# Two-layer attention and expert kernel: layer 0's routing and output scaling on POOL, a new order of the start

## The chip, the cores and the metric

The kernel runs on one core of one Trainium2 chip. Its engines work side by side, each on its own list of instructions, and wait for each other through semaphores: PE (TensorE, matrix products and transposes), DVE (VectorE), ACT (ScalarE), POOL (GpSimd) and SP (SyncE, which here only issues transfers). The metric is the device time of one execution in microseconds, as the median of repeated runs.

## The reference

Input is x of 4 batches with 1024 tokens of 128 numbers, all in float32. Two layers follow each other, each adding attention and experts to x.

```python
# layer 0, attention (16 heads of 8), on the layer-normalised x
q, k, v = xn @ Wq.T + bq, xn @ Wk.T + bk, xn @ Wv.T + bv      # q also times 8 ** -0.5
out = softmax(q k.T over keys) @ v;  x + out @ Wo.T + bo
# layer 0, experts (8 experts, 2 per token)
logits = xn @ Wg.T + bg;  the 2 largest probabilities, normalised, weigh
a = silu(gate) * up, with gate, up = split(xn @ w1e.T);  sum of weight * (a @ w2e.T)
# layer 1: attention over head dimensions with normalised weights, then 8 experts, 2 per token,
# gelu(x @ w1e.T + b1e) @ w2e.T + b2e
```

In the kernel, layer 0's attention and its choice of experts both start from the same normalised x, so the routing of layer 0 can run beside its attention.

## The kernel before, in words

**Start.** SP loads x in four transfers, one per batch, then layer 0's four matrices and its expert weights (L327 to L334); ACT issues the loads of layer 1's matrices and of the small tensors (L598). POOL makes constants and fills buffers (L471 to L500). PE waits for all weights, turns layer 0's matrices and the 24 tiles of expert weights in seven groups (L831 to L846), and ACT copies each group from PSUM. DVE first does the small work: biases, the split of a bias into three bf16 parts, and the squares and scaling of layer 1's matrices, with a root on ACT in between (L1225 to L1248). Then for each batch DVE normalises x (L1355), PE turns it and multiplies it by the query, key, value and router matrices, ACT and DVE copy the results, and DVE and POOL split queries and keys into three bf16 parts each (L1374, L526). SP stores the parts and loads them back in the layout of units (L351).

**Attention of layer 0.** A unit is four heads and half of the queries of a batch: eight units z per batch, 32 in all, numbered y. For each unit PE forms every score twice. First come the maxima: 32 blocks of 128 queries by 512 keys, in a ring of three PSUM banks, and DVE reduces each block to its row maximum (L1399). POOL negates the maximum in three bf16 parts (L531), PE turns it (L904), ACT copies it and SP stores it into the operand of the second pass (L388), so that the scores come out with the maximum taken off. Second, PE forms these scores, keys by queries (L959), also in a ring of three banks; ACT takes the exponential (L692); and PE multiplies by the values and a column of ones (L925), which gives the sums too. Maxima run two units ahead of the exponentials (AHEAD), and in PE's list each maximum block stands right behind a score block. When a unit's values are done, ACT copies them (L680), PE turns them back (L938, after the fifth of eight steps of the next unit), and DVE scales them (L1431): one reciprocal of 16 sums per partition and one product, put by hand behind the 22nd maximum of the unit.

**Routing of layer 0.** DVE does it in pieces, put by hand between maxima (L1414): `pick` and `pick_experts` in unit z = 1, `weigh` in unit 2, `keep_ranks`, `place` and `place_rows` in unit 4, `place_tiles` in unit 5. Each small step waits for the one before by a semaphore (`link`). PE counts the ranks at the end of unit 3 (L848). With the rows known, POOL sends the normalised tokens to their places in memory, 16 indirect transfers per batch in two runs of eight (L553), between negations.

**After attention** come layer 0's experts (PE, ACT, DVE in turn; SP moves groups of 512 rows) and, beside and behind them, layer 1, batch by batch.

## Time and profile before

| what | value |
|---|---|
| median of 3 runs | 1303.71 us (1302.88 to 1308.55) |
| profiled execution | 1301.36 us, of which span 1299.5 us |
| mean granted clock of PE | 0.955 |
| busy: PE, DVE, ACT, POOL | 1167.4, 904.0, 841.1, 345.9 us |
| chain that ended last, by engine | PE 54%, DVE 28%, ACT 5%, issue 5%, POOL 3%, DMA 3% |

The span runs from the first to the last instruction of one execution. Busy time is what an engine spent in instructions; PE's ends are modelled, so a busy PE is not a PE at its peak. A group of instructions has its count, its busy time, the mean length of one, and the idle time in front of it with what ended it. In a timeline, several instructions of a kind are merged into one line with their count; its length runs from the first start to the last end. The granted clock is 1.00 at 2.4 GHz and 0.50 at 1.2 GHz.

### The profile page before, as it was taken

The numbers are of one execution on the slowest core, as the hardware profiler recorded it, in microseconds if no ns is written. First come the engines' busy times: TensorE is split into PE (matmuls) and PEld (weight loads), VectorE is DVE, ScalarE is ACT, GpSimd is POOL, SyncE is SP. The second block draws the span as 40 slices with busy tenths as digits, with TensorE's granted clock in tenths as the row PEclk, the third lists the DMA queues.
The fourth block names the chain that finished last, engine by engine and source line by source line (L and its number), as shares of the span: only waits on it lengthen the run. The fifth ranks groups of instructions, "written<-read, shape, count | busy, mean of one in ns | idle before, by whom it ended". The sixth has DMA issues, their size and how long they took to land.

```text
span 1299.5 us, 27039 instructions
## 1 busy us (share of the span) xinstructions
PE 1167.4 (90%) x9360; PEld 568.2 (44%) x9393; DVE 904.0 (70%) x2086; ACT 841.1 (65%) x1530; POOL 345.9 (27%) x628
## 2 busy tenths in 40 slices
PE   2888999999999999999999998989889999999990
PEld 2531222222222222222222223778767777777770
DVE  3778999999999999999999950254554253644021
ACT  2422878888887888888878787334656466465440
POOL 4331010121210302112103032040724547632404
PEclk9865999999999999999999999989989999999995
DMA  9331000000100101001000311444312322321312
GB/s 321 131 129 39 8 27 28 20 24 27 43 27 3 43 28 35 16 21 43 28 2 18 111 39 42 114 126 110 111 46 61 89 66 78 92 77 49 98 34 73
DMA packets 84859, 80.37 MB, mean 62 GB/s; under 512 B 10590, under 2 KB 70294, under 8 KB 84729
## 3 DMA queue, kind: packets, MB, share of 16 engines
q1 hardware_dynamic: 75004, 61.42, 15.6%
q0 software_dynamic: 8192, 16.79, 4.4%
q8 instruction: 84, 1.38, 0.4%
q10 hardware_dynamic: 1536, 0.43, 0.2%
q14 instruction: 43, 0.35, 0.1%
HBM read 42.53 MB, written 35.69 MB: 60 GB/s over the span
## 4 chain that ended last, share of the span: by engine, by line
PE 54%; DVE 28%; ACT 5%; issue 5%; POOL 3%; DMA 3%; SPq 1%; POOLq 0%; DVEq 0%; ACTq 0%
DVE mpart L1399 22%; PE psum L925 11%; PE psum L959 10%; PE psum L1113 5%; PE psum L1091 5%; PE psum L898 5%; PE psum L1104 3%; PE psum L1010 3%; PE psum L1146 2%; POOL v_all L571 2%; PE psum L938 1%; PE psum L1164 1%; ACT probs L707 1%; PE psum L1094 1%; PE psum L1076 1%
## 5 line engine op out<-in xcount | busy, mean ns | idle before, releaser
L1399 DVE TENSOR_REDUCE mpart<-psum 128x1 f32<-128x512 f32 x1024 | 628.1, 683 | 17.1 <-PE psum L898 16.0
L692 ACT ACTIVATE probs<-psum 128x512 f32<-128x512 f32 x1024 | 551.9, 596 | 116.2 <-PE psum L959 109.2
L898 PE MATMUL psum<-ring 51*128 51x512 bf16 x1024 | 364.6, 399 | 27.9 <-DVE mpart L1399 18.8
L959 PE MATMUL psum<-ring 51*128 51x512 bf16 x1024 | 320.8, 384 | 5.0 <-DMA ring<-nmT 4.7
L925 PE MATMUL psum<-probs,v_all 128*9 128x256 f32 x4096 | 311.6, 382 | 0.4 <-ACT oT L680 0.4
L504 POOL TENSOR_TENSOR pool_pause<-ident 128x1 f32<-128x1 f32 x172 | 35.0, 204 | 610.4 <-DVE mx L1406 554.7
L707 ACT ACTIVATE probs<-psum 128x512 f32<-128x512 f32 x168 | 97.9, 595 | 134.8 <-PE psum L1104 82.0
L571 POOL DMA_INDIRECT v_all<-outs_dram,row_of x128 | 122.9, 960 | 177.6 <-DMA outs_dram<-probs 134.1
L898 PEld LDWEIGHTS psum<-ring 51*128 51x128 bf16 x1024 | 87.1, 93 | 154.7 <-DVE mpart L1399 151.1
L959 PEld LDWEIGHTS psum<-ring 51*128 51x128 bf16 x1024 | 67.5, 93 | 198.2 <-ACT probs L692 160.7
L925 PEld LDWEIGHTS psum<-probs,v_all 128*9 128x9 f32 x4096 | 64.4, 88 | 149.9 <-issue 98.3
L1113 PE MATMUL psum<-ring,probs 128*128 x768 | 107.7, 282 | 0.0
L1091 PE MATMUL psum<-ring,probs 128*128 x192 | 102.5, 616 | 2.1 <-DMA kept<-b_dram 1.6
L1565 DVE COPY probs<-psum 128x512 f32<-128x512 f32 x24 | 16.6, 690 | 121.4 <-PE psum L1113 109.4
L558 POOL DMA_INDIRECT rows_dram<-xn_st,row_of x64 | 64.7, 1011 | 136.5 <-DVE row_of L1339 118.2
L1113 PEld LDWEIGHTS psum<-ring,probs 128*128 128x128 f32 x768 | 97.7, 191 | 1.9
L558 POOL DMA_INDIRECT rows_dram<-xn_all,row_of x64 | 62.1, 971 | 18.8 <-issue 18.8
L1104 PE MATMUL psum<-ident,probs 128*128 128x128 f32 x384 | 58.4, 275 | 9.1 <-ACT probs L786 8.4
L1104 PEld LDWEIGHTS psum<-ident,probs 128*128 128x128 f32 x384 | 46.2, 141 | 40.3 <-issue 19.5
L786 ACT ACTIVATE probs<-psum 128x512 f32<-128x512 f32 x96 | 57.2, 596 | 7.4 <-remote 7.2
L1475 DVE SCALAR_TENSOR_TENSOR x_sb<-v_all,wt_cur,x_sb 128x128 f32<-128x128 f32 x128 | 35.0, 346 | 26.9 <-DMA v_all<-outs_dram,row_of 26.5
L1146 PE MATMUL psum<-w1T,probs 128*128 x192 | 49.6, 404 | 4.4 <-issue 2.5
(204 smaller groups left out, 1014.8 us busy)
## 6 DMA issues: line engine op xcount, KB each, us to landing
probs<-rows_dram SPq DMA_DIRECT2D x48, 256.0 KB, 3.0
outs_dram<-probs SPq DMA_DIRECT2D x48, 256.0 KB, 2.4
rows_dram<-ring SPq DMA_DIRECT2D x12, 512.0 KB, 6.2
qk_parts_dram<-attn SPq DMA_DIRECT2D x8, 768.0 KB, 3.6
ring<-qk_parts_dram SPq DMA_DIRECT2D x64, 96.0 KB
ring<-qk_parts_dram SPq DMA_DIRECT2D x64, 64.0 KB
x_sb<-_attn_hidden_states_dram SPq DMA_DIRECT2D x4, 512.0 KB, 7.0
ring<-qk_parts_dram SPq DMA_DIRECT2D x64, 32.0 KB
```

What stands on the lines that cost most here:

```text
L558: pool.indirect_dma_start(rows_dram[b], at, source(k), None).then_inc(sent[layer], 16)
L571: pool.indirect_dma_start(y_by_token[layer][:, i, :], None, outs_dram[b], at).then_inc(gathered[layer][r], 16)
L692: act.activation(probs[:, step % PSLOTS, h, :], psum[:, S_BANK + n % S_RING, :], ACT.Exp).then_inc(exp_done, 1)
L707: return act.activation(dst, src, ACT.Copy)
L898: pe.matmul(psum[:, A_BANK + j % A_RING, :], ring[rows, g, 0, h % HH, q0:q0 + P], ring[rows, g, 1, h % HH, kh * BANK:(kh + 1) * BANK], sta ...
L925: t = pe.matmul(psum[32 * h:32 * h + VW, PV_BANK, cols], v[:, s, z // HALVES * GH + h, :], probs[:, step % PSLOTS, h, cols], start=(s == 0 ...
L959: pe.matmul(psum[:, S_BANK + n % S_RING, :], ring[rows, g, 1, h % HH, s * P:(s + 1) * P], ring[rows, g, 0, h % HH, half * QH:(half + 1) * ...
L1091: pe.matmul(psum[:, 1 + u % 2, :], xgT[:, k % 2, u % BT * P:(u % BT + 1) * P], f1_flat[:, bass.ds(e * F1, F1)], start=True, stop=False)
L1104: t = pe.transpose(psum[:, 3 + v % 2, c * P:(c + 1) * P], hg[:, v % 2, c * P:(c + 1) * P], ident[:, :])
L1113: t = pe.matmul(psum[:, 5, v % BT * D:(v % BT + 1) * D], hT[:, v % 2, c * P:(c + 1) * P], f2_flat[:, bass.ds(e * F1 + c * P, D)], start=(c ...
L1146: t = pe.matmul(psum[:, 1 + 2 * j + k // 2, k % 2 * 2 * F0:(k % 2 + 1) * 2 * F0], xgT[:, j, k * P:(k + 1) * P], w1_flat[:, bass.ds(e * (2 ...
L1399: return dve.tensor_reduce(mpart[:, y % 2, kh, h, qt:qt + 1], psum[:, A_BANK + j % A_RING, :], AX.X, ALU.max).then_inc(amax_done, 1)
```

## The change

- **Output scaling.** ACT copies each unit's turned outputs with their sums from PSUM into a ring of four in SBUF (`stage_out`, in step 5 of the next unit). Every fourth unit DVE inverts 64 sums at once (`invert_sums`), and POOL forms the four products (`normalise`). PE's waits for the scaling become waits for the copy.
- **Routing of layer 0.** DVE keeps the eight largest of each token (`best`), their indices (`best_experts`) and three small operations on the ranks (`keep_ranks0`). The rest is done by POOL, written with differences, comparisons with zero and sums by halves where DVE compared and reduced. The weights of all batches are formed after attention, from one exponential (`weigh0`).
- **POOL's order.** In each unit the negated maximum comes first, then sends in fours (from unit 5 to unit 0 of the next batch), then routing or scaling.
- **Start.** SP loads x of batch 0, then the matrices, then the other batches and the expert weights. DVE normalises batch 0 ahead of the small work. PE turns only layer 0's matrices and the two routers before batch 0; the expert weights and layer 1's matrices are turned in the second unit of maxima (`turn_late`, seven groups, each behind four maxima). The first negated maximum is turned in the middle of that unit instead of behind it.

The rest of `place` is as DVE had it. `place_rows` on POOL has eight operations (a difference of 192 numbers, a sum of 64, two products of 64, three sums by halves, a cast) and a pause behind each link, and `place_tiles` goes on from its first line with three sums by halves, a minimum, a product, three sums and a cast.

```diff
+        n_o, n_sum, n_diff = O_RING * QT * GH * VW, O_RING * QT * GH, TILES * E
+        o_st = spare[:, 0:n_o].rearrange("p (r n) -> p r n", r=O_RING)
+        rsum = spare[:, n_o:n_o + n_sum].rearrange("p (r q h) -> p r q h", r=O_RING, q=QT)
+        diff = spare[:, n_o + n_sum:n_o + n_sum + n_diff].rearrange("p (t e) -> p t e", e=E)
...
-            for b in range(B):
-                sp.dma_start(x_sb[:, b * NT:(b + 1) * NT, :], x_view[:, b * NT:(b + 1) * NT, :]).then_inc(x_loaded, 16)
+            sp.dma_start(x_sb[:, 0:NT, :], x_view[:, 0:NT, :]).then_inc(x0_loaded, 16)
             for c, w in enumerate((Wq, Wk, Wv, Wo)):
                 sp.dma_start(mat_raw[:, c, :], w).then_inc(mats_loaded, 16)
+            for b in range(1, B):
+                sp.dma_start(x_sb[:, b * NT:(b + 1) * NT, :], x_view[:, b * NT:(b + 1) * NT, :]).then_inc(x_loaded, 16)
             sp.dma_start(w1_raw, w1.rearrange("e (c p) d -> p (e c) d", p=P)).then_inc(exp0_loaded, 16)
...
+            def normalise(n):
+                pool.wait_ge(sums_inverted, n + 1)
+                pause()
+                for y in range(n * O_RING, (n + 1) * O_RING):
+                    b, g, half = y // Z, y % Z // HALVES, y % HALVES
+                    dst = attn[:, b * NT + half * QT:b * NT + (half + 1) * QT, g * GH * HD:(g + 1) * GH * HD]
+                    o = o_st[:, y % O_RING, :].rearrange("p (q h c) -> p q h c", q=QT, h=GH)
+                    pool.tensor_tensor(dst.rearrange("p q (h d) -> p q h d", h=GH), o[:, :, :, 0:HD],
+                                       rsum[:, y % O_RING, :, :].unsqueeze(3).to_broadcast([P, QT, GH, HD]), ALU.mult).then_inc(norm_done, 1)
+                pool.wait_ge(norm_done, (n + 1) * O_RING)
...
+            def pick_experts(b):
+                pool.wait_ge(picked, b * 2 + 2)
+                pause()
+                pool.tensor_tensor(gap0[:, b * NT:(b + 1) * NT, 0], top[:, :, 1], top[:, :, 0], ALU.subtract).then_inc(gap_ready[0], 1)
+                link(pool.tensor_copy(topf[:, :, :], topi[:, :, 0:TOP]))
+                for r in range(TOP):
+                    t = pool.tensor_tensor(placed[:, r, :, :], iota_f[:, :].unsqueeze(1).to_broadcast([P, NT, E]),
+                                           topf[:, :, r:r + 1].to_broadcast([P, NT, E]), ALU.subtract)
+                link(t)
+                link(pool.tensor_scalar(onehot[:, :, :, :], placed[:, :, :, :], 0.0, None, ALU.is_equal))
+                pool.tensor_tensor(picks[:, :, :], onehot[:, 0, :, :], onehot[:, 1, :, :], ALU.add).then_inc(picks_ready[0], 1)
+                pool.wait_ge(picks_ready[0], b + 1)
...
+            def place(b):
+                pool.wait_ge(ranks_copied[0], b * 3 + 3)
...
+            def place_tiles(b):
+                link(pool.tensor_scalar(over[:, :, :], diff[:, :, :], 0.0, None, ALU.is_ge))
...
+            def send_beside(b, first):
+                pool.wait_ge(rows_ready[0], b + 1)
+                if b == 0 and first == 0:
+                    pool.wait_ge(rows_zeroed, 16 * ZERO_DMAS * B)
+                    pool.wait_ge(x_kept, B)
+                for i in range(first, first + SENDS_BESIDE):
+                    at = bass.IndirectOffsetOnAxis(ap=row_of[:, 0, b, i:i + 1], axis=0)
+                    pool.indirect_dma_start(rows_dram[b], at, xn_all[:, b * NT + i % NT, :], None).then_inc(sent[0], 16)
+            def attention(b):
+                for z in range(Z):
+                    y = b * Z + z
+                    if y + 1 < B * Z:
+                        negated(y + 1, (y + 1) % HALVES)
+                    if z == 0 and b:
+                        send_beside(b - 1, 3 * SENDS_BESIDE)
+                    if z == 2:
+                        pick_experts(b)
+                    if z == 4:
+                        place(b)
+                        place_rows(b)
+                    if z == 5:
+                        place_tiles(b)
+                    if z >= 5:
+                        send_beside(b, (z - 5) * SENDS_BESIDE)
+                    if y and z % O_RING == 0:
+                        normalise(y // O_RING - 1)
+            negated(0, 0)
+            pool.wait_ge(biases_ready, 2)
             for b in range(B):
+                attention(b)
+            send_beside(B - 1, 3 * SENDS_BESIDE)
+            normalise(B * Z // O_RING - 1)
...
+            deviation(0, 0)
+            act.wait_ge(mp_steps, 1)
+            act.activation(mp_st[:, 0:4], mp_st[:, 0:4], ACT.Sqrt).then_inc(mp_roots, 1)
+            act.wait_ge(wT_ready, 1)
...
-            copy_max(0, 0)
+            for i in range(N_LATE):
+                if i == NA // 2 // GH:
+                    copy_max(0, 0)
+                act.wait_ge(wT_ready, 2 + i + 1)
...
+            def stage_out(y):
+                act.wait_ge(o_turned, y + 1)
+                if y >= O_RING and y % O_RING == 0:
+                    act.wait_ge(norm_done, y)
+                o = psum[:, AUX_BANK, :].rearrange("p (n c) -> p n c", n=QT * GH)
+                act.activation(o_st[:, y % O_RING, :].rearrange("p (n c) -> p n c", c=VW), o[:, :, 0:VW], ACT.Copy).then_inc(o_staged, 1)
...
+                            if h == 2 and s == 5 and b * Z + z >= 1:
+                                stage_out(b * Z + z - 1)
...
+            act.wait_ge(gap_ready[0], B)
+            act.activation(gap0[:, :, 1], gap0[:, :, 0], ACT.Exp).then_inc(gap_exp[0], 1)
...
-            pe.wait_ge(exp0_loaded, 32)
...
+            def turn_late(i):
+                if i == 0:
+                    pe.wait_ge(exp0_loaded, 32)
+                if i >= LATE_RING:
+                    pe.wait_ge(wT_copied, 3 + i - LATE_RING + 1)
+                if i == N_LATE - 1:
+                    pe.wait_ge(mp_steps, 2)
...
-            turn_max(0, 0)
+                    if y and j % GH == GH - 1 and j // GH < N_LATE:
+                        turn_late(j // GH)
+                    if y and j == NA // 2:
+                        turn_max(0, 0)
+            pe.wait_ge(wT_copied, 3 + N_LATE)
...
-                            pe.wait_ge(ranks_copied[0], b + 1)
+                            pe.wait_ge(ranks_copied[0], b * 3 + 2)
...
-                                pe.wait_ge(norm_done, b * Z + z - 1)
+                                pe.wait_ge(o_staged, b * Z + z - 1)
...
+                    dve.wait_ge(x0_loaded, 16)
+                    dve.wait_ge(consts, 7)
...
             normalised(0)
+            small_work()
+            dve.wait_ge(filled, 4)
...
+            def best(b):
+                dve.wait_ge(logits_saved, B)
+                if b:
+                    dve.wait_ge(picks_ready[0], b)
+                for k in range(NT):
+                    t = dve.max(top[:, k, :], logit_all[:, b * NT + k, :])
+                t.then_inc(picked, 1)
+            def best_experts(b):
+                dve.wait_ge(picked, b * 2 + 1)
+                for k in range(NT):
+                    t = dve.max_index(topi[:, k, :], top[:, k, :], logit_all[:, b * NT + k, :])
+                t.then_inc(picked, 1)
+            def keep_ranks0(b):
+                dve.wait_ge(ranks_ready[0], b + 1)
+                if b:
+                    dve.wait_ge(tiles_ready[0], b)
+                dve.tensor_scalar(count_i[:, :], psum[:, AUX_BANK, NT * E:(NT + 1) * E], float(P - 1), None, ALU.add).then_inc(ranks_copied[0], 1)
+                dve.tensor_copy(ranks[:, 0:NT * E], psum[:, AUX_BANK, 0:NT * E]).then_inc(ranks_copied[0], 1)
+                dve.wait_ge(ranks_copied[0], b * 3 + 1)
+                dve.tensor_scalar(count_i[:, :], count_i[:, :], ROW_BITS, None, ALU.bitwise_and).then_inc(ranks_copied[0], 1)
+            def invert_sums(n):
+                dve.wait_ge(o_staged, (n + 1) * O_RING)
+                if n:
+                    dve.wait_ge(norm_done, n * O_RING)
+                o = o_st[:, :, :].rearrange("p r (n c) -> p (r n) c", c=VW)
+                dve.reciprocal(rsum[:, :, :, :].rearrange("p r q h -> p (r q h)"), o[:, :, HD]).then_inc(sums_inverted, 1)
...
+                        if (z, j) == (1, 8):
+                            best(b)
+                        if (z, j) == (1, 26):
+                            best_experts(b)
+                        if (z, j) == (4, 2):
+                            keep_ranks0(b)
                         if j == 2 and (z + 1 < Z or not last):
                             whole_maximum(b, z + 1)
-                        if b * Z + z and j == 5 * GH + 1:
-                            normalise(b * Z + z - 1)
-                        route_step(b, z, j, route)
+                        if j == 26 and b * Z + z and z % O_RING == 0:
+                            invert_sums((b * Z + z) // O_RING - 1)
...
+            def weigh0(link):
+                dve.wait_ge(gap_exp[0], 1)
+                link(dve.tensor_scalar(gap0[:, :, 2], gap0[:, :, 1], 1.0, None, ALU.add))
+                link(dve.reciprocal(wt_all[:, 0, :, 0], gap0[:, :, 2]))
+                link(dve.tensor_tensor(wt_all[:, 0, :, 1], gap0[:, :, 1], wt_all[:, 0, :, 0], ALU.mult))
+            route = chain(route_link, 0)
+            dve.wait_ge(tiles_ready[0], B)
+            weigh0(route)
```

## Rows read from the trace of the kernel before

**Rows 1.** The page's groups of instructions: count, busy us, mean ns, idle before.

```profile
L1399 DVE TENSOR_REDUCE mpart<-psum 128x1 f32<-128x512 f32 x1024 | 628.1, 683 | 17.1 <-PE psum L898 16.0
```

**Rows 2.** DVE's timeline, batch 1 into batch 2: start us, length us, instruction.

```profile
317.37 0.17 DVE L1406 TENSOR_TENSOR mx<-mpart 128x16 f32<-128x16 f32 x1
...
321.33 0.63 DVE L1284 MAX8 top<-logit 128x8 f32<-128x8 f32 x8
...
333.62 0.08 DVE L1291 MATCH_VALUE_LOAD topi<-top,logit 128x8 f32 x1
...
334.83 0.17 DVE L1293 CAST topf<-topi 128x16 f32<-128x16 uint32 x1
...
382.44 0.23 DVE L1317 COPY ranks<-psum 128x72 f32<-128x72 f32 x1
...
426.64 0.17 DVE L1406 TENSOR_TENSOR mx<-mpart 128x16 f32<-128x16 f32 x1
...
438.53 0.25 DVE L1436 RECIPROCAL rsum<-psum 128x16 f32<-128x16 f32 x1
...
439.02 7.26 DVE L1399 TENSOR_REDUCE mpart<-psum 128x1 f32<-128x512 f32 x12
...
447.07 0.17 DVE L1406 TENSOR_TENSOR mx<-mpart 128x16 f32<-128x16 f32 x1
...
487.93 0.17 DVE L1406 TENSOR_TENSOR mx<-mpart 128x16 f32<-128x16 f32 x1
```

**Rows 3.** ACT's timeline in the last two units of attention.

```profile
769.22 0.59 ACT L680 ACTIVATE oT<-psum 128x512 f32<-128x512 f32 x1
...
773.63 0.26 ACT L670 ACTIVATE nmT<-psum 48x128 bf16<-48x128 bf16 x1
...
788.04 0.59 ACT L680 ACTIVATE oT<-psum 128x512 f32<-128x512 f32 x1
```

**Rows 4.** The timeline of all engines around a negated maximum in batch 0.

```profile
268.08 0.96 POOL L558 DMA_INDIRECT rows_dram<-xn_all,row_of  x1 [0.30 <-issue]
...
278.73 0.22 POOL L544 TENSOR_TENSOR nm<-nm_rest,nm 128x16 bf16<-128x16 f32 x1
...
281.52 0.23 PE L904 MATMUL psum<-ident_bf,nm 128*128 128x128 bf16 x1
```

**Rows 5.** PE's timeline at the start; in brackets its idle time and what ended it.

```profile
19.96 1.09 PE L836 MATMUL psum<-ident,at_st 128*128 128x128 f32 x4 [19.96 <-DMA probs<-in_L_ffn_w_dram]
20.84 5.05 PE L836 MATMUL psum<-ident,probs 128*128 128x128 f32 x24
...
28.67 2.05 PE L866 MATMUL psum<-ident,xn_st 128*128 128x128 f32 x8 [2.23 <-DVE xn_st L1269]
```

**Rows 6.** DVE's timeline at the start.

```profile
14.18 0.76 DVE L1229 CAST iota_f<-iota_i 128x8 f32<-128x8 int32 x1
...
27.41 2.14 DVE L1269 TENSOR_SCALAR xn_st<-x_sb,bn_mv,rstd 128x128 f32<-128x128 f32 x8
...
44.45 1.90 DVE L1262 TENSOR_SCALAR rstd<-bn_mv 128x8 f32<-128x8 f32 x1
```

**Rows 7.** ACT's timeline at the start.

```profile
17.25 0.20 ACT L612 ACTIVATE mp_st<-mp_st 128x4 f32<-128x4 f32 x1 [6.50 <-DVE mp_st L1241]
```

**Rows 8.** POOL's timeline at the start.

```profile
14.61 0.31 POOL L500 MEMSET nm<- 128x256 bf16 x1
...
44.20 2.12 POOL L528 TENSOR_TENSOR attn<-at_st,attn 128x1024 bf16<-128x1024 f32 x1
```

**Rows 9.** The chain of work that ended last, between first maxima and first scores.

```profile
118.54 0.23 PE psum L904
...
123.43 1.03 PE psum L959 x2
```

**Rows 10.** Stages: length, busy us (instructions) of PE, PEld, DVE, ACT, POOL, PEclk, DMA, GB/s.

```profile
81.00:90.00 9.00, 7.80 (x16) 1.38 (x14) 8.97 (x15) 0.00 (x0) 3.79 (x5) 0.64 0.47 165
...
100.00:110.00 10.00, 9.74 (x18) 1.62 (x17) 9.90 (x18) 0.00 (x0) 1.81 (x10) 0.50 0.13 40
```

More of the change, by code:

```diff
@@ L516, in chain @@
                 return link
+            link = chain(small_link, 0)
             pool.wait_ge(const_fill, 5)
@@ L521, in _ @@
             for b in range(0, B):
-                link = chain(split_link[1], b * SPLIT_LINKS)
                 part, rest = qk_parts[:, 1, :, :], q_k_f[1][:, :]
@@ L544, in negated @@
                 pool.tensor_tensor(part[2], nm_rest[:, :, :], part[1], ALU.subtract).then_inc(nm_ready, 1)
-            def negated_units(first, end):
-                for i in range(first, end):
-                    for half in range(HALVES):
-                        negated(i * HALVES + half, half)
+                pool.wait_ge(nm_ready, y + 1)
+            def normalise(n):
[8 more added lines that the diff above has]
+                pool.wait_ge(norm_done, (n + 1) * O_RING)
@@ new lines, in place, with place_rows @@
+            def place(b):
+                pool.wait_ge(ranks_copied[0], b * 3 + 3)
+                pause()
+                link(pool.tensor_copy(runs[:, 0, 4:], count_i[:, :]))
+                for i, d in enumerate((1, 2, 4)):
+                    link(pool.tensor_tensor(runs[:, i + 1, 4:], runs[:, i, 4:], runs[:, i, 4 - d:4 - d + E], ALU.add))
+                link(pool.tensor_tensor(base[:, :], runs[:, 3, 4:], runs[:, 0, 4:], ALU.subtract))
+            def place_rows(b):
+                ends = runs[:, 3, 4:]
+                pool.tensor_tensor(diff[:, :, :], tile_row[:, :].unsqueeze(2).to_broadcast([P, TILES, E]),
+                                   ends.unsqueeze(1).to_broadcast([P, TILES, E]), ALU.subtract)
+                link(pool.tensor_tensor(pos[:, :, :], ranks[:, 0:NT * E].rearrange("p (t e) -> p t e", e=E), base[:, :].unsqueeze(1).to_broadcast([P, NT, E]), ALU.add))
+                for r in range(TOP):
+                    t = pool.tensor_tensor(placed[:, r, :, :], onehot[:, r, :, :], pos[:, :, :], ALU.mult)
+                link(t)
+                at = placed[:, :, :, :].rearrange("p r t e -> p (r t) e")
+                for n in (4, 2, 1):
+                    link(pool.tensor_tensor(at[:, :, 0:n], at[:, :, 0:n], at[:, :, n:2 * n], ALU.add))
+                pool.tensor_copy(row_of[:, 0, b, :], at[:, :, 0]).then_inc(rows_ready[0], 1)
+                pool.wait_ge(rows_ready[0], b + 1)
@@ L1369, in batch @@
                     normalised(b + 1)
[L1371 removed]
+                link = chain(split_link, b * SPLIT_LINKS)
                 part, rest = qk_parts[:, 0, :, :], q_k_f[0][:, :]
```

213 lines of the change are left out of this document (90 added, 123 removed).

## Prediction

> **What bounds the kernel now.** I began with the page's table of 40 slices and its groups by line, to find the longest stage and its busiest engine. From 123 to 806 us the kernel is in layer 0's attention, and two thirds of DVE's work in the whole program is one group, the row maximum: 1024 reductions, 628.1 us busy, with only 17.1 us of idle time in front of them [rows 1]. Their mean of 683 ns overstates their price, because neighbours overlap: twelve in a row take 7.26 us [rows 2], 0.60 from one start to the next.
>
> Then I read that timeline through one batch [rows 2]. The small maximum L1406 comes once per unit and serves as a clock. From 426.64 to 447.07 is a unit without routing: 20.43 us. From 317.37 to 487.93 is a whole batch of eight units: 170.56 us, so routing adds 170.56 - 8 x 20.43 = 7.12 us per batch. Inside the plain unit DVE runs reduction on reduction; the output scaling stands between them from 438.53 to 439.02, 0.49 us. So what leaves DVE here leaves the path.
>
> How far that goes is seen where there are no maxima: the last two units run from one output copy to the next in 788.04 - 769.22 = 18.82 us [rows 3]. PE and ACT can do a unit in that, 1.6 us less than now. DVE at 20.43 is the bound, and after losing half a microsecond per unit it still is.
>
> **The change, part by part.**
>
> *Output scaling.* Per unit DVE loses 0.49 us [rows 2]. Of 32 units, the first has no predecessor to scale and the last two have no maxima, so 29 count: 29 x 0.49 = 14.2 us. DVE gets one reciprocal over 64 numbers in every fourth unit. The reciprocal of 16 numbers at 438.53 takes 0.29 us to its successor; four times the numbers I put at 0.5 us (bounds 0.29 and 4 x 0.29). Seven stand in units with maxima: +3.5 us. Net -10.7.
>
> *Staging by ScalarE.* ACT gets one copy of 144 numbers per partition from PSUM per unit. Nearest rows: the small copy L670 at 0.26 us and the 512-wide output copy at 0.59 [rows 3]; I take 0.26, as 144 numbers are nearer to it. It waits for the turned outputs, which PE issues before the scores that ACT works on two exponentials later, so behind it stand only exponentials whose scores lie in banks already. ACT's spare time of 1.6 us per unit hides it. Without that cover it would cost 30 x 0.26 = 8 us; below nothing it can't go, since nothing is taken from ACT in a plain unit. I charge 1.5 us for coupling through the three-bank rings. PE's waits for DVE's scaling become waits for this copy, which is a unit old by then: nothing. At the end of attention PE waits for one such copy instead of DVE's two operations; I count that as nothing too.
>
> *Routing.* Of 7.12 us per batch three pieces stay on DVE: eight MAX8 (0.63), eight index searches (333.62 to 334.83, 1.21 with a link's wait that goes; I take 1.1), and keeping the ranks, which grows from one copy of 0.23 to three small operations with one wait between them, about 0.45 [rows 2]. Together about 2.15, so 5.0 us per batch, 20 us in all. Bounds: 4.5 (all small waits stay) and 5.6 (the growth hides behind PE).
>
> The weights' three operations go behind attention, once for all batches, where DVE waits for ACT's first SILU anyway: nothing, or 0.8 us without that cover.
>
> *What POOL takes over.* Its operations take 0.22 us for 16 numbers, and 2.12 for 1024 [rows 4, 8], so about 0.3 for 64 and 0.55 for 192, plus 0.2 for each pause between links. Choosing experts in unit 2: about 3 us. Ranks to rows in unit 4: about 6, then four scalings of 128 numbers, 2 us, after DVE's 27th reduction. Tiles in unit 5: about 5, and four sends. A send takes 0.96 plus 0.30 [rows 4], so four are 5 us; there are as many as before, only in fours. What must not be late is the negated maximum: now it ends at 278.95 and PE turns it at 281.52 [rows 4], a slack of 2.57 us. In each unit it comes first in POOL's order, and the longest list behind it, unit 5's, ends about 13 us into a unit of 20. In units 0 and 4 the scaling waits for reduction 27, 17 us into the unit, and is through by 19; the next maximum comes at 22. So cost 0.
>
> *First maxima negated early.* Today PE turns the first negated maximum only after two whole units of maxima (118.54), and attention starts after copy and four stores, at 123.43 [rows 9]. The change turns it halfway through the second unit; the 4.9 us go entirely, since DVE and PE have then nothing to wait for but the first exponential. -4.9.
>
> *Expert weights turned late.* Today the first transposition waits until 19.96 for the last expert weight, and 24 expert tiles follow, 5.05 us; batch 0 starts at 28.67 [rows 5]. Moved into the second unit of maxima, each of seven groups of up to four costs PE 4 x 0.21 = 0.85 us, as at 20.84, and twice that at the granted clock of 0.50 in this stretch [rows 10]. Between two groups lie four maxima, 2.4 us of DVE's time, in which PE has gaps, and its three banks let it be late by about a maximum. Bounds: 0, if gaps and banks take all, and 7 x 1.7 = 12, if they take nothing at half clock. I take 2.0, a group and a bit at half clock, because the gaps lie beside every group.
>
> *Batch 0 first.* On SP's queue three of the four x loads move behind the four matrices and stay ahead of the expert weights; the bytes are the same, and batch 1 needs them only after the small work. PE no longer waits for expert weights. What is late next is DVE's new order: normalise batch 0, then the small work (biases, squares of layer 1's weights), whose root ACT takes before it copies the turned matrices that PE needs. Two rows show what the first step meets. A tensor_scalar of 8 numbers, started at 44.45, lasts 1.90 us, until POOL's operation from 44.20 to 46.32 is over [rows 6, 8]; a cast of 8 numbers at 14.18 lasts 0.76, until POOL's last fill ends at 14.92 [rows 6, 8]. The normalisation's tensor_scalars now come while POOL fills its buffers, so I let them wait until 14.9. Then reciprocal and eight writes (0.3 + 2.14 [rows 6]) plus ACT's root give 17.5; the small work from 14.18 to ACT's root at 17.25 [rows 6, 7] without its 0.6 of stall takes 2.6, so 20.1; the root (0.20 [rows 7]) and four small copies, about 1.2 together at 0.2 to 0.4 each, so PE begins batch 0 at 21.3 and not at 28.67: -7.4. If nothing had to wait, the small work would start at 14.1, where it starts today behind its loads, and PE would begin at 18.4: -10.2. If PE's clock is low at that point and the loads slower, -5. From batch 0 on the chain (split, stores, loads of units, next batch) is the same and moves along.
>
> The Trainium skill, SBUF — State Buffer, section "Who interferes with whom", says that DVE's copies, casts and tensor_scalars in a two-port mode and POOL's instructions lock each other out for a whole instruction. The trace agrees at 44.45 and 14.18. By that rule the sum has -7.4 here; without it, -10.2.
>
> **Sum.** The profiled execution took 1301.36 us (span 1299.5, 1.9 around it); the median of the three runs is 1303.71, 2.3 above. 1301.4 - 10.7 + 1.5 - 20 - 4.9 + 2.0 - 7.4 = 1261.9. I predict 1262.
>
> **Rivals.**
>
> *The rings take back the scaling.* DVE's pause of 0.49 us comes right after PE's output transposes, when DVE has caught up with PE. If PE used it to get ahead, plain units stay near 20.43, and only routing and the start are gained: 1262 + 14 = 1276. For it: that place, and that the rings are only three banks deep. Against: for the same reason PE can't carry a lead past the end of a unit, so what it gains in the pause is cut there anyway. 0.17.
>
> *The start is held by something else*, POOL's fills, the zero stores on SP's queue or a low clock: then the 7.4 don't come, 1269. For it: SP's twelve zero stores of 512 KB and POOL's fills stand in front either way. Against: batch 0 needs SP only after its projections and its split, and in front of PE's start stand no zero stores. 0.13.
>
> *The change does not unload DVE*, because DVE waits for POOL before the ranks or the best: nothing gained in attention, about 1292 to 1301. Against: every such wait is for a step most of a batch old. 0.03.
>
> *Slower: POOL's new work locks DVE out.* Per batch POOL gets about 35 operations of 0.25, 25 pauses of 0.19 and 8 scalings and fills of 0.45: 17 us, 68 in all. If the reductions waited for all of it: 1262 + 68 = 1330; from 40 of the 68 on it is slower than before. For it: the two waits above. Against: from 81 to 90 us POOL was busy 3.79 us and DVE still finished 15 reductions in 8.97 us, the same 0.6 each as without POOL [rows 10]. 0.05.
>
> The Trainium skill, same page and section, has that lock as its rule, and excepts tensor_reduce from it on this chip; the stretch from 81 to 90 agrees.
>
> **How the numbers follow.** My forecast has 0.62, with its own range: low, with no coupling, routing at -22.4, turns at 0 and a start at -10.2, 1301.4 - 10.7 - 22.4 - 4.9 - 10.2 = 1253; high, with ACT's copy half exposed (+4), routing at -18, turns at +7 and a start at -5, 1301.4 - 10.7 + 4 - 18 - 4.9 + 7 - 5 = 1274. The range reaches to the first rival and somewhat past it, 1253 to 1280; what lies outside is the last two rivals and the tails, under 2 in 10. A change of 0.5% is 6.5 us, about what this kernel's measurement can tell from none. Faster by more: 0.62 + 0.17 + 0.13 = 0.92; within: 0.03; slower: 0.05.
>
> **What would show it.** In the profile after: L1406's counterpart in plain units every 19.95 us, in a batch 163 us; PE's transposes of batch 0 near 21 us, with DVE's tensor_scalar before them stretched until 14.9; no idle PE between the last first maxima and the first scores; reductions of 0.6 us beside POOL's work; POOL idle before each small maximum. Wrong would be: plain units above 20.2, DVE idle in front of reductions growing far beyond 17 us, or PE waiting for the turned maximum.

## The result and the profile after

The changed kernel takes 1261.76 us (median, 1256.7 to 1262.23), beside 1303.3 us for the kernel before on the same chip: ratio 0.9672, 95% interval 0.9628 to 0.9717. The forecast was 1262. The profiled execution took 1261.98 us, span 1260.0, 39.5 less than the 1299.5 of before.

| stage, in the profiled executions | before, us | after, us | difference |
|---|---|---|---|
| start to DVE's first reduction | 81.03 | 74.85 | -6.2 |
| first reduction to the second small maximum | 44.88 | 44.32 | -0.6 |
| second small maximum to the end of attention (PE's next stage starts) | 679.94 | 649.76 | -30.2 |
| end of attention to the end of the span | 493.65 | 491.07 | -2.6 |

The page's group of reductions, as in [rows 1]: nearly the same busy time and idle time, so DVE still runs reduction on reduction, and what was saved is what stood between them.

```profile
L1516 DVE TENSOR_REDUCE mpart<-psum 128x1 f32<-128x512 f32 x1024 | 626.7, 683 | 18.5 <-PE psum L1011 17.1
```

DVE's timeline, answering [rows 2]: the small maximum as the clock.

```profile
302.57 0.17 DVE L1523 TENSOR_TENSOR mx<-mpart 128x16 f32<-128x16 f32 x1
...
404.39 0.17 DVE L1523 TENSOR_TENSOR mx<-mpart 128x16 f32<-128x16 f32 x1
...
424.33 0.17 DVE L1523 TENSOR_TENSOR mx<-mpart 128x16 f32<-128x16 f32 x1
...
464.60 0.16 DVE L1523 TENSOR_TENSOR mx<-mpart 128x16 f32<-128x16 f32 x1
```

A plain unit is 424.33 - 404.39 = 19.94 us (20.43 before; 19.95 was foretold), batch 1 is 464.60 - 302.57 = 162.03 (170.56; 163). ACT, against [rows 3], and with the new copy between:

```profile
732.59 0.59 ACT L773 ACTIVATE oT<-psum 128x512 f32<-128x512 f32 x1
...
742.48 0.28 ACT L781 ACTIVATE v_cur<-psum 128x144 f32<-128x144 f32 x1
...
751.42 0.59 ACT L773 ACTIVATE oT<-psum 128x512 f32<-128x512 f32 x1
```

The last two units still come 18.83 us apart; the copy of 0.28 us is hidden even there. Now the start, against [rows 5, 6, 8]: DVE's timeline first, then POOL's and PE's.

```profile
7.95 7.00 DVE L1379 TENSOR_SCALAR rstd<-bn_mv 128x8 f32<-128x8 f32 x1
...
15.47 2.14 DVE L1386 TENSOR_SCALAR xn_st<-x_sb,bn_mv,rstd 128x128 f32<-128x128 f32 x8
```

```profile
7.29 3.51 POOL L510 MEMSET ring<- 128x4096 f32 x1
10.74 3.94 POOL L511 MEMSET v_all<- 128x4608 f32 x1
14.62 0.31 POOL L512 MEMSET nm<- 128x256 bf16 x1
```

```profile
21.18 1.97 PE L979 MATMUL psum<-ident,xn_st 128*128 128x128 f32 x8 [4.64 <-ACT routerT L724]
```

The tensor_scalar of 8 numbers stands still for 7.00 us, through three of POOL's fills, until the last ends at 14.93, and PE starts batch 0 at 21.18 behind ACT's copy of the router weights (21.3 was foretold, by this route).

Next the chain of waits in the second unit of maxima. In the kernel before, ahead of [rows 9], PE's maxima stand there in one piece:

```profile
102.98 15.55 PE psum L898 x26
```

In the changed kernel the late turns stand between them, and one pattern repeats for all seven groups:

```profile
97.90 0.61 PE psum L1011
98.50 1.04 PE psum L941 x4
99.55 0.55 PE psum L1011
100.12 0.70 DVE mpart L1516
100.87 0.61 PE psum L1011
...
117.33 0.61 PE psum L1011 x2
117.94 0.42 PE psum L1076
```

Read it as a closed loop: a block waits for a reduction to free its bank, the four transposes stand behind it, the next block behind them, and a reduction waits for that block. Four maxima take 100.87 - 97.90 = 2.97 us instead of 2.39 (4 x 15.55 / 26). The last two lines show the other half of the step: the last blocks of maxima run into the first scores with nothing between. The windows of this stretch (PE busy, PEld, DVE, ACT, POOL, granted clock, DMA share, GB/s), against [rows 10]:

```profile
85.00:95.00 10.00, 9.22 (x18) 1.59 (x17) 9.90 (x18) 0.00 (x0) 0.00 (x0) 0.50 0.31 93
95.00:105.00 10.00, 8.92 (x28) 3.78 (x29) 8.62 (x16) 1.79 (x3) 1.82 (x10) 0.50 0.11 33
```

DVE goes from 9.90 to 8.62 busy of 10 at the same clock of 0.50.

One thing was not foretold. In batches 2 and 3 the two units at and behind the index searches take 1.3 us more than in batches 0 and 1. PE's row and the windows around it in batch 2:

```profile
481.68 0.39 PE L1011 MATMUL psum<-ring 51*128 51x512 bf16 x1 [0.43 <-DVE mpart L1516]
```

```profile
478.00:484.00 6.00, 5.22 (x47) 1.30 (x47) 6.00 (x26) 4.63 (x9) 0.00 (x0) 1.00 0.04 5
484.00:488.00 4.00, 3.93 (x25) 0.60 (x25) 2.72 (x7) 1.81 (x5) 0.72 (x4) 0.57 0.34 106
488.00:492.00 4.00, 4.00 (x46) 1.31 (x44) 3.96 (x7) 3.92 (x8) 3.42 (x17) 1.00 0.31 95
```

PE idles in front of a block, the granted clock goes to 0.57 in the next four microseconds, most of them at the lower of its two levels, and DVE, at 2.72 of 4, waits for PE.

Of the 2.6 us behind attention, 1.75 are one landing of gathered rows, in the chains of waits of before and after:

```profile
863.24 5.37 DMA v_all<-outs_dram,row_of
```

```profile
826.19 3.62 DMA v_all<-outs_dram,row_of
```

This can't be put down to the change: in the changed kernel run again, unaltered, that landing took 5.47 us and the stage 492.74.

### The profile page after: what moved, and what is told of

The parts are those of the page before. It is cut to its first block, busy times and chain, and to the rows that moved or that the text cites. A ratio compares the mean times of both kernels' runs of the same rounds, so it can differ in the third digit from the quotient of the medians.

```text
span 1260.0 us, 27237 instructions
## 1 busy us (share of the span) xinstructions
PE 1150.8 (91%) x9393; PEld 565.6 (45%) x9393; DVE 881.4 (70%) x1929; ACT 839.1 (67%) x1559; POOL 407.3 (32%) x880
## 4 chain that ended last, share of the span: by engine, by line
PE 63%; DVE 22%; ACT 5%; issue 4%; POOL 3%; DMA 2%; SPq 1%; POOLq 0%; DVEq 0%; ACTq 0%
DVE mpart L1516 17%; PE psum L1042 15%; PE psum L1076 14%; PE psum L1230 5%; PE psum L1208 5%; PE psum L1011 4%; PE psum L1221 3%; PE psum L1127 3%; PE psum L1263 2%; POOL v_all L640 2%; PE psum L1055 1%; PE psum L1281 1%; PE psum L1211 1%; ACT probs L811 1%; PE psum L985 1%
## 5 line engine op out<-in xcount | busy, mean ns | idle before, releaser
L1011 PE MATMUL psum<-ring 51*128 51x512 bf16 x1024 | 352.5, 401 | 16.0 <-DVE mpart L1516 12.6
L1076 PE MATMUL psum<-ring 51*128 51x512 bf16 x1024 | 320.0, 386 | 0.4 <-ACT probs L793 0.2
L516 POOL TENSOR_TENSOR pool_pause<-ident 128x1 f32<-128x1 f32 x276 | 54.6, 198 | 531.3 <-DVE mx L1523 398.3
```

The lines of the kernel that those rows point to most:

```text
L1011: pe.matmul(psum[:, A_BANK + j % A_RING, :], ring[rows, g, 0, h % HH, q0:q0 + P], ring[rows, g, 1, h % HH, kh * BANK:(kh + 1) * BANK], sta ...
L1076: pe.matmul(psum[:, S_BANK + n % S_RING, :], ring[rows, g, 1, h % HH, s * P:(s + 1) * P], ring[rows, g, 0, h % HH, half * QH:(half + 1) * ...
```

## The experiments

Differences are against the changed kernel, 1261.76 us, and 1261.52 when it ran again beside three of the experiments (the 95% intervals of the ratios to the kernel before are 0.2% to 0.6% wide to either side, or 3 to 8 us, so smaller differences are read from stages, not from medians; beside the experiments the kernel before took 1302.9 to 1306.26 us). Distances between small maxima, read from DVE's timeline, in us:

| kernel | first reduction to second small maximum | plain unit | unit with searches, and the next (batch 1; 2) | batch 1 |
|---|---|---|---|---|
| before | 44.88 | 20.43 | 23.27, 21.28; 23.27, 21.29 | 170.56 |
| after | 44.32 | 19.94 | 21.39, 19.94; 22.26, 20.39 | 162.03 |
| late turns spread | 44.96 | 19.93 | 21.40, 19.92; 21.39, 19.93 | 161.97 |
| scaling on DVE | 44.30 | 20.42 | 21.88, 20.42; 22.73, 20.89 | 165.09 |
| routing on DVE | 44.33 | 19.93 | 23.62, 21.42; 23.62, 21.40 | 170.71 |
| routing on DVE, spread | 44.33 | 19.93 | 22.49, 19.94; 22.50, 19.93 | 165.72 |
| first maximum turned late | 48.68 | 19.93 | 21.40, 19.94; 21.39, 19.93 | 162.01 |
| turns in the batch loop | 40.54 | 19.93 | 21.40, 19.93; 21.39, 19.93 | 161.98 |
| searches apart | 44.33 | 19.94 | 21.13, 19.94; 21.13, 19.94 | 161.78 |
| all together | 40.55 | 19.93 | 21.13, 19.93; 21.13, 19.92 | 161.71 |

### Attention: scaling

```diff
+dve.reciprocal(rsum, o[..., HD]); dve.tensor_tensor(attn, o, rsum, mult)   # each unit, from PSUM
-stage_out(y) on ACT, invert_sums on DVE, normalise on POOL
```

> Only the output scaling goes back to DVE (reciprocal and multiply in each of the 32 units, nothing staged by ScalarE, nothing scaled by POOL); routing and start stay as changed. Theory A (attention is paced by DVE's instructions): 31 units get 0.49 to 0.54 us longer, 7 reciprocals of 0.45 us go, about +11 to +13 us, so 1273 to 1274 us, a plain unit 20.4 us instead of 19.94. Rival (the scaling lay beside something else, as ScalarE or the block rings): plain units stay at 19.9, time 1261 to 1264 us.

Measured 1273.1 us, +11.3 to +11.6 (9.6 by the ratios to the kernel before, 0.9746 and 0.9672). DVE's timeline, two small maxima of a plain unit with the scaling between them:

```profile
407.52 0.17 DVE L1517 TENSOR_TENSOR mx<-mpart 128x16 f32<-128x16 f32 x1
419.40 0.24 DVE L1556 RECIPROCAL v_cur<-psum 128x16 f32<-128x16 f32 x1
419.68 0.29 DVE L1559 TENSOR_TENSOR attn<-psum,v_cur 128x128 f32<-128x128 f32 x1
427.94 0.17 DVE L1517 TENSOR_TENSOR mx<-mpart 128x16 f32<-128x16 f32 x1
```

20.42 us: the half microsecond is back in the unit. The rival that the rings would take the scaling back is out.

### Attention: routing

```diff
-pick_experts, place, place_rows, place_tiles on POOL
+the same operations on DVE, linked as in the kernel before, at (1,8) (1,26) (4,2) (4,8) (4,26) (5,8)
 # (unit, maximum) in the batch; the weights stay behind attention
```

> Only the routing of layer 0 goes back to DVE (logit copy, maxima, indices, one-hots, places, rows and tiles; the four weight instructions stay behind attention); scaling and start stay as changed. Theory A (DVE paces attention): per batch about 7.2 us of routing on DVE against 1.65 now, so +5.4 to +5.6 us per batch and +22 us in all, 1283 to 1285 us, a batch 167.5 us instead of 162. Rival (part of the gain in attention came from elsewhere, as reductions running beside fewer other instructions): less than +15 us, under 1277 us.

Measured 1294.91 us (1289.96 to 1296.77), +33: more than either theory had. PE's row behind the searches, and windows:

```profile
330.20 0.39 PE L1004 MATMUL psum<-ring 51*128 51x512 bf16 x1 [1.30 <-DVE mpart L1509]
```

```profile
322.00:328.00 6.00, 6.00 (x68) 1.91 (x64) 5.82 (x17) 5.08 (x12) 0.00 (x0) 1.00 0.00 1
328.00:334.00 6.00, 4.49 (x33) 0.90 (x32) 5.71 (x20) 3.16 (x6) 0.00 (x0) 0.79 0.11 30
334.00:340.00 6.00, 5.68 (x40) 1.09 (x40) 4.05 (x8) 3.60 (x7) 1.80 (x10) 0.64 0.30 94
...
396.00:402.00 6.00, 6.00 (x41) 0.97 (x44) 4.48 (x9) 2.69 (x6) 1.47 (x7) 0.53 0.01 3
```

DVE's stretch of searches, cast, one-hots and picks leaves PE idle for 1.30 us, the granted clock falls, and DVE is at 4.05 of 6. The last line is the same behind the row places, so it comes twice in each batch. So a second experiment kept DVE's instructions and took the stretches apart.

```diff
-for k in range(8): max_index(k)            # all at (1,26)
+max_index(k) at (1, 16 + k), one behind each maximum
-place_rows at (4,26)
+place_rows at (4,18)
```

> As with the routing back on DVE, but no stretch of it is long: the eight index searches stand one behind each of eight maxima instead of eight in a row, and the row places come eight maxima earlier, so that they don't meet the reciprocal of the row sums. DVE has the same instructions. Theory A (of the 33 us that the routing cost there, 18 us are DVE's instructions and the rest is TensorE's granted clock, which fell to half for about 6 us each time a stretch of 2 us on DVE had left TensorE idle for over 1 us, twice in a batch at 2.0 to 2.4 us): the clock stays at 1.00 through attention and the time is 1280 to 1284 us. Rival (the routing costs 33 us on DVE for another reason, as its waits for its own results): it stays at 1291 to 1296 us.

Measured 1274.32 us (1270.55 to 1276.38): 20.6 us less with the same instructions, more than the 11 to 15 foretold. The clock in the searches' stretch:

```profile
310.00:320.00 10.00, 9.76 (x91) 2.62 (x90) 9.97 (x32) 8.08 (x17) 0.00 (x0) 1.00 0.01 1
320.00:330.00 10.00, 9.36 (x81) 2.61 (x85) 9.74 (x21) 7.77 (x16) 1.79 (x10) 1.00 0.16 45
```

So of the 33 us, 13 by the medians are the instructions (3.7 us a batch by the table, 165.72 - 162.03, 14.8 in four) and 20 the way they stood. The expected 5.5 us a batch is the price in the kernel before, where the instructions stood in a row, too, with the clock up. It also holds the four operations on the weights in unit 2, which took DVE from 356.00 to 356.85, 0.85 us a batch, and which neither experiment puts back.

### POOL and ACT: is their new work hidden?

```diff
+pool: two tensor_tensor 128x1024 behind the work of units 1, 3, 6, 7
```

> POOL gets two more 128x1024 float32 multiplies in four of every eight units of attention (32 in all), whose result nothing uses. Theory A (POOL's work is hidden as long as its chain is done before the next negated maximum is due, and its tensor_tensor instructions do not stop DVE's reductions): time within 2 us of the changed kernel, 1260 to 1264 us, reductions still 0.60 us. Rival (POOL's instructions take the shared read port from DVE): each multiply stops DVE for as long as it runs; with 2 us or more of each, +60 us or more. Third way (POOL's queue then becomes late for the negated maxima or the row sends): TensorE idle in front of turned maxima, +5 to +20 us.

Measured 1261.36 us: nothing. POOL's timeline, then DVE's beside it:

```profile
411.86 1.89 POOL L681 TENSOR_TENSOR xT_st<-xn_st 128x1024 f32<-128x1024 f32 x1
```

```profile
404.14 10.41 DVE L1527 TENSOR_REDUCE mpart<-psum 128x1 f32<-128x512 f32 x17
```

Seventeen reductions in 10.41 us, 0.61 each, with the multiply inside: 32 x 1.89 = 60 us more of POOL cost nothing. The lock that would have made the change slower does not reach the reductions.

```diff
+act: eight copies 128x16 in front of each staged output
```

> ScalarE gets eight small copies (128x16) in front of each staged output, 256 in all, whose results nothing uses; about 0.12 to 0.2 us each, so 1 to 1.6 us more of ScalarE in a unit of 19.94 us, in which it is busy 17.6 now. Theory A (ScalarE has over 2 us of slack in a unit, so that the staged copy of 0.28 us costs the units nothing, where the prediction gave it 1.5 us in all): plain units 19.9 to 20.0 us, but the last two units, whose maxima are done and which ScalarE sets at 18.83 us, get longer by the added copies: +3 to +5 us, 1264 to 1266 us. Rival (ScalarE's instructions are coupled to TensorE and DVE by the score ring, and part of every one added reaches the pace): plain units over 20.3 us, +10 us or more.

Measured 1263.46 us; plain units 19.96, against 19.93 to 19.94. ACT's timeline:

```profile
730.28 0.59 ACT L774 ACTIVATE oT<-psum 128x512 f32<-128x512 f32 x1
740.17 0.72 ACT L785 ACTIVATE act_more<-psum 128x16 f32<-128x16 f32 x8
...
749.58 0.59 ACT L774 ACTIVATE oT<-psum 128x512 f32<-128x512 f32 x1
```

Eight copies took 0.72 us, not 1 to 1.6. They cost a plain unit 0.03, and one of the last two, where ACT was thought to be the bound, 19.30 - 18.83 = 0.47, so +3 to +5 for these was too much as well. The prediction's 1.5 us of coupling is not there.

### The first maximum

```diff
-turn_max(0, 0) in the middle of the second unit's blocks
+turn_max(0, 0) behind the last of them
```

> Only the turn of the first maximum goes back behind the second unit's blocks, with its copy and its stores; everything else stays as changed. Theory A (the chain of turn, copy, store and landing stood bare between the last block and the first score, 4.89 us in the kernel before): +4.5 to +5.0 us, 1266 to 1267 us, TensorE idle over 4 us ahead of the first score. Rival (the stretch of the late turns is bound by TensorE, and the copies of the late groups, which now end just before the first score, would hide part of that chain): +2 us or less.

Measured 1263.5 us (1261.78 to 1267.13), by the median the rival's +2. PE's first score:

```profile
120.00 0.58 PE L1075 MATMUL psum<-ring 51*128 51x512 bf16 x1 [4.73 <-issue]
```

The wait is back, and the stage is 48.68 instead of 44.32, +4.4: theory A by the stage. This execution had its first reduction 1.1 us earlier and no fall of the clock in batches 2 and 3 (2.7 us in the profile after), which is why its span does not show it; the median, with its interval, can't tell 2 from 4.

```diff
-if y and j % 4 == 3: four transposes behind this block, ACT copies the group
+one transpose behind every second block of both units
```

> The late turns are spread: one transpose behind every second score block of both maxima units, instead of four in a row behind every fourth block of the second. Theory A (the second unit of the first maximum grew by 5.0 us, 42.5 against 37.5, because each group of four transposes of 1.04 to 1.11 us stands in one piece in front of a block that the maxima wait for, and leaves DVE idle 0.49 us eight or nine times): single transposes of about 0.27 us fit into the slack that TensorE has beside every pair of maxima, DVE's idle time there goes to near nothing, first score at 112 to 113 us instead of 117.33, time about 1257 us. Rival (TensorE at its low clock has no slack left, so the same 9 us of transposes cost the same wherever they stand): two units together still 80 us, time 1261 to 1262 us.

Measured 1260.12 us, and the stage is 44.96, 0.6 longer than before the spread: the rival's answer. PE's timeline and windows:

```profile
96.91 0.47 PE L957 MATMUL psum<-ident,probs 128*128 128x128 f32 x1
98.28 0.47 PE L957 MATMUL psum<-ident,probs 128*128 128x128 f32 x1
```

```profile
85.00:95.00 10.00, 10.00 (x23) 2.14 (x21) 9.39 (x15) 1.12 (x2) 0.00 (x0) 0.50 0.33 99
95.00:105.00 10.00, 10.00 (x22) 2.22 (x21) 9.31 (x16) 1.19 (x2) 1.82 (x10) 0.50 0.06 19
```

Two blocks and a transpose take 98.28 - 96.91 = 1.37 us and PE is busy 10.00 of 10, DVE 9.3. A lone transpose is 0.40 from its start to the next block's, where one in a group of four costs 0.26 (1.04 / 4). Spread, they leave PE no gap at this clock; in groups PE has gaps (8.92 busy of 10 above), but the loop keeps it from using them. So a third version takes them out of the stretch:

```diff
-turn_late in the second unit of maxima
+turn_late(0..3) behind the values of batch 2, turn_late(4..6) behind those of batch 3
```

> The seven late groups of transposes move out of the first maximum into the batch loop: four behind the last values of batch 2, where TensorE waits 5.3 us for DVE at a higher clock, three behind those of batch 3, ahead of the first maximum. Theory A (the 5.0 us that the second unit of the first maximum grew are transposes at TensorE's low clock, with TensorE the bound of that stretch, as the spread transposes showed): the second unit is back at 37.5 to 38 us, the transposes lie in waits that were there, and the time falls by 4 to 5 us against the changed kernel, to 1256 to 1258 us. Rival (the waits in the batch loop are not free: ScalarE's copies of the turned groups delay the next batch's own copies, or the first maximum starts later by what they take): the gain is 0 to 2 us.

Measured 1257.93 us, beside 1261.52: 3.6 us less, and the stage falls by 3.8 to 40.54. The first reduction came no later, at 73.42; in ten executions of kernels with the changed kernel's start, itself twice among them, it came between 73.12 and 75.31. PE's projection of batch 3, first in the changed kernel run again, then here:

```profile
63.58 6.32 PE L985 MATMUL psum<-xT_st,matT 128*128 128x512 f32 x8 [0.95 <-ACT xT_st L734]
```

```profile
62.20 3.70 PE L991 MATMUL psum<-xT_st,matT 128*128 128x512 f32 x8 [0.82 <-ACT xT_st L735]
```

The same eight matmuls take 3.70 instead of 6.32 us, and the granted clock from 61 to 75 us is 0.94 instead of 0.76. With transposes in PE's wait ahead of them they took 3.70 in both profiled versions that have them (this one and the last below), without them 5.18 to 6.74 in eleven executions. But batch 2's projection took 6.72 here, so what this is worth to the whole start is not shown; the gain that is shown is the 3.8 of the stage.

### The start, and all together

```diff
-tensor_scalar(rstd, var, eps, add); 8 x tensor_scalar(xn, x, mean, rstd)
+tensor_tensor(rstd, var, eps_bc, add); 2 x subtract, 2 x mult as tensor_tensor     # batch 0 only
```

> Batch 0's variance offset and normalisation on DVE are written as tensor_tensor instructions in place of tensor_scalar. Theory A (the 7.00 us of the first tensor_scalar are a wait for POOL's fills, which the tensor_tensor form does not have): the offset takes under 1 us at 8 us, the normalisation is done by 14 us, the small work starts when its loads land at 16.2 us instead of 17.52, and TensorE starts batch 0 at 19.7 to 20.0 us instead of 21.18; time 1 us less at most. Rival (DVE waits for POOL's fills in either form): the offset still ends at 14.9 us, TensorE starts at 21.2 us or later.

Measured 1262.91 us (1260.41 to 1263.16): no gain that the median shows; the first reduction came at 73.59, inside the 73.12 to 75.31 of the start as changed. DVE's and PE's timelines:

```profile
7.94 0.17 DVE L1383 TENSOR_TENSOR rstd<-bn_mv,eps_bc 128x8 f32<-128x8 f32 x1
```

```profile
19.92 1.97 PE L980 MATMUL psum<-ident,xn_st 128*128 128x128 f32 x8 [3.26 <-ACT routerT L725]
```

0.17 us in place of 7.00, beside the same fill, and PE at 19.92: the wait for the fills was a matter of the instruction's form. (Batch 0 was then written by 13.84, but DVE's small work stood until its last load had landed, at 16.26, so PE gained only 1.26 us.) The Trainium skill, SBUF — State Buffer, section "Who interferes with whom", says that tensor_scalar can enter a two-port mode and then contends with POOL, and that tensor_tensor has no such mode and contends only with POOL instructions that read SBUF. Both rows agree: POOL's fills only write.

```diff
+turns in the batch loop, batch 0 by tensor_tensor, index searches one behind each of eight maxima
-ACT: root of the weight norms, then matrix and router copies; PE: waits for all of them
+ACT: matrix copies first, router copies and root behind batch 0's x; PE: waits for the matrices alone
```

> A version meant to beat both: the late groups in the batch loop, batch 0 normalised by tensor_tensor, the two small weight transposes and ScalarE's root of the weight norms moved behind batch 0's own transposes, so that TensorE's start waits for neither, and the index searches of a batch put one behind each of eight maxima instead of eight in a row. Theory A: TensorE starts batch 0 at 14 to 15 us instead of 21.18, of which the stores of q and k in the batch loop take back up to half; the transposes give 4 to 5 us; the eight searches in a row leave TensorE idle 0.4 us, behind which the granted clock fell in two batches of four at 1.3 us each, and spread they don't. Sum 1247 to 1253 us. Rival (the batch loop is paced by its stores and loads, so an earlier start is worth nothing, and the clock falls anyway): 1256 to 1258 us.

Measured 1250.16 us (1247.94 to 1252.61), ratio to before 0.959 (0.957 to 0.961), where the changed kernel beside it had 0.9668 (0.9644 to 0.9692): the best of all, 11.4 us under it. PE:

```profile
15.05 1.94 PE L982 MATMUL psum<-ident,xn_st 128*128 128x128 f32 x8 [6.39 <-DVE xn_st L1411]
```

Against the changed kernel beside it PE starts 6.1 us earlier (21.18) and the first reduction comes at 69.97, 5.3 earlier (3.15 at the least, against the ten executions); which of the changes at the start brought how much was not separated. 3.8 come from the turns. In attention behind them the searches are what differs, 646.32 us against 648.53; they were tried alone too:

```diff
-for k in range(8): max_index(k)            # all at (1,26)
+max_index(k) at (1, 16 + k), one behind each maximum
```

> Only the eight index searches of a batch are taken apart: one behind each of eight maxima in unit 1, instead of eight in a row behind the 27th. Theory A (the row of searches leaves TensorE idle 0.43 us, behind which the granted clock fell in some batches of some executions, at 1.3 us each, and costs 0.26 us besides): units with the searches take 21.13 us in every batch, the granted clock stays at 1.00 from batch 1 to the end of attention, and the time is 1 to 3 us below the changed kernel's 1261.5 to 1261.8 us. Rival (the clock falls at other places then, or the searches' pieces each cost as much): 1261 to 1263 us.

Measured 1260.35 us (1258.6 to 1260.81), at the upper end of theory A, but the ratio, 0.9669, is that of the changed kernel run again, 0.9668, so the whole time shows no gain. The stages do: 21.13 us in every batch, 646.27 us from the second small maximum to the end of attention (649.76 and 648.53 in the changed kernel), and the clock stays at 1.00 from 250 to 700 us.

The changed kernel, unaltered, beside three of these:

> The changed kernel itself, unaltered, on the same chip as the three runs beside it, so that differences of a few us can be read. All theories: 1257 to 1263 us.

Measured 1261.52 us (1259.42 to 1264.8). In this execution the two units behind the searches were longer in batch 0 and not in batches 2 and 3 (21.39, 19.93): whether and where the clock falls changes from execution to execution. In nine profiled executions of versions with the searches in a row and the routing on POOL, these units were 1.3 us longer in 10 of 36 batches; in three of versions with the searches apart, in none of 12.

## Why the prediction was right, and where it was not

The time, 1262, came out in part by luck: terms missed in both directions and cancelled.

- **Scaling, -10.7.** Borne out: +11.3 to +11.6 when undone.
- **Coupling through ACT, +1.5.** Not there: 0.03 us a unit for 0.72 us of added copies.
- **Routing, -20.** 5.0 us a batch was too little. Batch 1 lost 170.56 - 162.03 = 8.53, of which scaling, 8 x 0.49 less two inversions of 0.40 to 0.45, is 3.0 to 3.1: 5.4 to 5.5 a batch, 22 in all, near the bound of 5.6. But the falls of the clock behind the searches gave 2.7 back in the profiled execution, and the prediction's text had no such step: it took DVE's instructions to cost their own time, whatever PE does in their shadow.
- **First maxima negated early, -4.9.** The wait is gone as foretold, worth 4.4 by the stage.
- **Expert weights turned late, +2.0.** The failed step. By the stage it is +3.8 (44.32 against 40.54 without them). A group cost PE 1.04 us at the clock of 0.50, not the 1.7 that the prediction got by doubling 0.85, but about 0.58 of it (2.97 - 2.39) reached the path, twice the 0.29 that 2.0 for seven groups means. The prediction let the gaps beside every group and the three banks take most of a group at half clock. The chain shows why they can't: the block ahead of the transposes has itself just waited for a bank, so 0.61 + 1.04 + 0.55 of PE and 0.70 of DVE close a loop of 2.9 us. The bounds (0 to 12) held it; the value taken between them did not.
- **Start, -7.4.** PE's start is right at -7.5, with its cause. Whether it "moves along" stays open: 6.2 arrive at the first reduction of the profiled execution, and 5.7 to 7.9 in the ten executions, all beside the one execution of before; in the ten PE starts batch 0 at 21.17 to 21.19 and the first reduction comes at 73.12 to 75.31. So the 1.3 missing lies within what executions differ by. The projections, for one, took 6.76 + 3.70 + 5.40 + 5.54 us here and 5.71 + 3.70 + 5.86 + 6.32 when the same kernel ran again.
- **What is behind attention, 0.** -2.6 in the profiled execution, -0.9 when the changed kernel ran again (492.74): no effect of the change is shown.

Summed from the first small stages: -7.4 + 2.0 - 4.9 = -10.3 foretold up to the second small maximum, -6.7 measured; -29.2 in attention, -30.2 measured; 0 behind it, -2.6 measured.

The rivals: the rings (out, by the scaling put back), the held start (out), DVE not unloaded (out), POOL's lock on the reductions (out, by 60 us more of POOL).

**Open.** In the kernel before PE idles behind the searches just as long, and the clock stays up. Its row, and windows there:

```profile
336.31 0.39 PE L898 MATMUL psum<-ring 51*128 51x512 bf16 x1 [1.30 <-DVE mpart L1399]
```

```profile
333.00:336.00 3.00, 2.01 (x21) 0.41 (x13) 2.90 (x23) 2.42 (x5) 0.00 (x0) 1.00 0.00 0
336.00:339.00 3.00, 2.27 (x15) 0.59 (x15) 3.00 (x6) 1.33 (x3) 0.00 (x0) 1.00 0.14 35
```

Why an idle time of 1.30 us lets the clock fall in one kernel and not in the other, and one of 0.43 in some batches only, no run here settles.

## What to carry to other kernels

Where one engine paces a stage, an instruction that leaves it is worth its distance from start to start. But look also at what a long stretch on that engine does to the others: the same routing on DVE cost 33 us in a row and 13 us apart. Before moving work into another engine's gaps, follow the chain there: if the instruction ahead of the gap already waits for the pacing engine, the gap is part of the loop. Work without a deadline belongs in a wait at which the engine would otherwise stand: the late turns cost 3.8 us among the maxima and nothing that shows in the batch loop.

## What was new of the hardware

- A tensor_scalar of 8 numbers waited 7.00 us through three fills of POOL in a row and did not get in between them, though each fill was an instruction of its own; the tensor_tensor form took 0.17.
- With transposes put into PE's wait, the granted clock of the stretch with the matmuls behind it was 0.94 and 0.96 over 14 us in two executions, and eight matmuls there took 3.70 us; in eleven executions without them it was 0.75 to 0.88, and 5.18 to 6.74 us.
- With maxima and single transposes PE was, by the profile, busy 10.00 of 10 us in two windows in a row (85 to 105 us), and yet its granted clock stayed at 0.50.
- An idle time of PE of 0.43 us in attention was followed, in some batches, by microseconds at the lower clock, and the two units there were 1.3 us longer. With idle times of 1.30 and 1.07 us in each batch, the two units at each were 2.6 and 2.4 us longer than with the same instructions spread (23.62 + 21.42 against 22.49 + 19.94, 23.35 + 21.94 against 22.23 + 20.65).
